# Rounding one of six value parts on GpSimd instead of VectorE in a quantised cross-attention

**Profiler page.** How to read it: one execution, slowest core, us unless ns; L and a number is a source line. 1 busy time by engine, 2 the same in 40 slices (tenths; PEclk the granted TensorE clock), 3 DMA queues, 4 the chain that set the end, 5 groups by cost and what they waited for, 6 DMA issues and landing times. The chain is left out here.

```text
span 1428.6 us, 18573 instructions; the slowest of 8 cores (1412.4 to 1428.6 us)
## 1 busy us (share of the span) xinstructions
PE 1212.9 (85%) x6723; PEld 796.1 (56%) x6723; DVE 1006.0 (70%) x1957; ACT 461.6 (32%) x718; POOL 514.4 (36%) x457
## 2 busy tenths in 40 slices
PE   4799989999999969997999999466777875898857
PEld 3475675675766748564666667234454562366622
DVE  3587685685786996378776669578999881677841
ACT  2132231232322312221322222135776790641011
POOL 2343343443444444233343343146445531051200
PEclk9999999999999999999999999888999898898979
DMA  8788989979677556224999946787778867998000
GB/s 226 224 233 189 262 228 237 244 228 264 162 204 187 148 136 192 59 79 116 288 261 277 284 111 177 114 272 257 246 253 281 291 215 196 307 300 262 1 4 5
DMA packets 201482, 286.54 MB, mean 201 GB/s; under 512 B 31592, under 2 KB 132456, under 8 KB 201264
## 3 DMA queue, kind: packets, MB, share of 16 engines
q1 hardware_dynamic: 187712, 259.12, 64.5%
q10 hardware_dynamic: 13680, 26.23, 5.8%
HBM read 219.61 MB, written 65.71 MB: 200 GB/s over the span
## 5 line engine op out<-in xcount | busy, mean ns | idle before, releaser
L335 PE MATMUL banks<-kv_w_hi,kv_ctxT_hi 128*128 128x512 f32 x808 | 339.8, 421 | 26.2 <-POOL kv_ctxT_lo L401 17.3
L335 PE MATMUL banks<-kv_w_hi,kv_ctxT_lo 128*128 128x512 f32 x808 | 320.4, 396 | 0.0
L335 PE MATMUL banks<-kv_w_lo,kv_ctxT_hi 128*128 128x512 f32 x808 | 320.1, 396 | 0.0
L416 POOL TENSOR_TENSOR kv_kn<-kv_kn,kv_ks 128x512 f32<-128x512 f32 (+1 forms) x101 | 105.9, 1049 | 380.7 <-DVE kv_kn L465 380.7
L335 PEld LDWEIGHTS banks<-kv_w_hi,kv_ctxT_hi 128*128 128x128 f32 x808 | 154.5, 191 | 91.3 <-issue 62.9
L394 ACT CAST kv_k<-kv_r 128x512 bf16<-128x512 f32 (+1 forms) x101 | 62.1, 615 | 384.5 <-DVE kv_r L473 384.5
L401 POOL TENSOR_TENSOR kv_ctxT_lo<-kv_ctxT,kv_ctxT_hi 128x512 fp32r<-128x512 f32 (+1 forms) x101 | 131.2, 1299 | 146.1 <-ACT kv_ctxT_hi L371 146.1
L335 PEld LDWEIGHTS banks<-kv_w_hi,kv_ctxT_lo 128*128 128x128 f32 x808 | 154.1, 191 | 35.9
L335 PEld LDWEIGHTS banks<-kv_w_lo,kv_ctxT_hi 128*128 128x128 f32 x808 | 154.9, 192 | 28.2 <-issue 1.0
L1663 POOL TENSOR_TENSOR ca_values<-ca_values,ca_v_scale_inv 128x1088 f32<-128x1088 f32 (+1 forms) x48 | 118.6, 2475 | 116.0 <-DMA ca_values<-v_d 105.8
L457 DVE TENSOR_TENSOR kv_kn<-banks,kv_bias 128x512 f32<-128x512 f32 (+1 forms) x101 | 69.3, 686 | 106.2 <-PE banks L335 105.8
(11 more groups left out here) (400 smaller groups left out, 1899.2 us busy)
## 6 DMA issues: line engine op xcount, KB each, us to landing
kv_ctxT<-ctxT SPq DMA_DIRECT2D x50, 512.0 KB, 10.9
v_d<-kv_values SPq DMA_DIRECT2D x25, 1024.0 KB, 8.9
kA_d<-kv_k SPq DMA_DIRECT2D x50, 512.0 KB, 8.4
common<-ctxT SPq DMA_DIRECT2D x24, 1024.0 KB, 16.9
common<-ctx ACTq DMA_DIRECT2D x48, 512.0 KB
common<-kA_d SPq DMA_DIRECT2D x48, 512.0 KB, 6.0
ca_values<-v_d SPq DMA_DIRECT2D x40, 544.0 KB, 5.5
kB_d<-kv_k SPq DMA_DIRECT2D x25, 512.0 KB, 10.8
```

Of the source, the lines that this page charges most:

```text
L335: last = self.env.nc.tensor.matmul(bank, a[:, c, :], b[:, c, f], start=c == 0 and m == 0, stop=c == ND - 1 and m == 2)
L416: nc.gpsimd.tensor_tensor(heads, heads, repeat(self.ks[j % 2][0:n, 0, :].rearrange("p (h a) -> p h a", a=1), 2, HD), ALU.mult).then_inc(se ...
```

**Timings so far.**

| | before |
|---|---|
| time, median of 3 executions | 1431.61 us |
| the three executions | 1430.08, 1521.57, 1431.61 us |
| time of the profiled execution | 1430.31 us |
| its span on the slowest core (of 8: 1412.4 to 1428.6) | 1428.6 us |
| busy over the span: PE, VectorE, ScalarE, GpSimd | 1212.9, 1006.0, 461.6, 514.4 us |
| GpSimd's products of value parts (48) | 118.6 us, mean 2475 ns |
| VectorE's roundings of value parts (48) | 71.1 us, mean 1482 ns |
| score copies, roundings and the rest of VectorE between 945 and 1182 us | 207.9 us busy |

**Task.**

```python
kv = (cond @ Wkv + bkv).reshape(1, -1, 2, H, hd)
...
v = _fq_sym(v, axis=2)          # s = max|v| / 127 over the keys; clip(round(v / s)) * s
attn = jnp.einsum('bhqd,bhkd->bhqk', q, k)
attn = jax.nn.softmax(attn.astype(jnp.float32), axis=-1)
attn = _fq_unsigned(attn, axis=-1)
out = jnp.einsum('bhqk,bhkd->bhqd', attn, v)
```

**Patch.** Of the six parts of each pair, part 3 is rounded by GpSimd directly behind its own product of that part. The semaphore that counted roundings is split in two, one for each engine, and waits on both replace the waits on the one. VectorE waits for the pair before last to be finished ahead of every part and not of the first alone. GpSimd does so ahead of its rounding. The places at which VectorE rounds the other five stay, and so does the order in which SyncE issues loads.

```diff
+    POOL_ROUNDS = (3,)
...
+            def by_pool(n):
+                return n % NV in POOL_ROUNDS
+
+            def rounded(n):
+
+                return (vq_pool if by_pool(n) else vq_dve), sum(by_pool(m) == by_pool(n) for m in range(n + 1))
...
                         if n >= V_RING:
-                            sp.wait_ge(vq_ready, n - V_RING + 1)
+                            sp.wait_ge(*rounded(n - V_RING))
...
-                    sp.wait_ge(vq_ready, NV * NP)
+                    sp.wait_ge(*rounded(NV * NP - 1))
+                    sp.wait_ge(*rounded(NV * NP - 2))
...
                             nc.gpsimd.tensor_tensor(v_, v_, repeat(scale, 1, b - a), ALU.mult).then_inc(v_scaled, 1)
+                            if by_pool(n):
+                                pool.wait_ge(v_scaled, n + 1)
+                                if p >= 2:
+                                    pool.wait_ge(pv_done, (p - 1) * NCH)
+                                nc.gpsimd.tensor_scalar(vq[p % 2][:, a:b, :], v_, MAGIC, MAGIC, ALU.add, ALU.subtract).then_inc(vq_pool, 1)
...
-                        pe.wait_ge(vq_ready, p * NV + next(i for i, (_, b) in enumerate(V_PARTS) if b >= min(ts[-1] + 1, KT - 1)) + 1)
+                        part = p * NV + next(i for i, (_, b) in enumerate(V_PARTS) if b >= min(ts[-1] + 1, KT - 1))
+                        pe.wait_ge(*rounded(part))
+                        if part:
+                            pe.wait_ge(*rounded(part - 1))
...
                         n, (a, b) = p * NV + i, V_PARTS[i]
+                        if by_pool(n):
+                            return
                         dve.wait_ge(v_scaled, n + 1)
-                        if p >= 2 and i == 0:
+                        if p >= 2:
                             dve.wait_ge(pv_done, (p - 1) * NCH)
-                        nc.vector.tensor_scalar(vq[p % 2][:, a:b, :], vin[:, n % V_RING, 0:b - a, :], MAGIC, MAGIC, ALU.add, ALU.subtract).then_inc(vq_ready, 1)
+                        nc.vector.tensor_scalar(vq[p % 2][:, a:b, :], vin[:, n % V_RING, 0:b - a, :], MAGIC, MAGIC, ALU.add, ALU.subtract).then_inc(vq_dve, 1)
```

More of the change, by code:

```diff
@@ L1598, in cross_attention @@
             built, vmaxT_full, diag_ready, v_scale_full = sem("built"), sem("vmaxT_full"), sem("diag_ready"), sem("v_scale_full")
-            v_scale_ready, v_scaled, vq_ready = sem("v_scale_ready"), sem("v_scaled"), sem("vq_ready")
+            v_scale_ready, v_scaled = sem("v_scale_ready"), sem("v_scaled")
+            vq_dve, vq_pool = sem("vq_by_dve"), sem("vq_by_pool")
             s_full, s_out, exp_done = sem("s_full"), sem("s_out"), sem("exp_done")
```

**Estimate beforehand.** VectorE was taken as the tightest engine of the cross-attention stage, not alone beside DMA and TensorE. 7 to 11 us gained, 2 to 4 lost, net about -6.5 us: 1425 us predicted, range 1417 to 1434 us.

**Outcome.** Slower: a run takes 0.71% more time than it did.

The kernel became slower: 1449.32 us (median of 11 executions, 1436.35 to 1489.09) against 1433.48 us for the kernel before (also the median of 11). In some executions of either kernel the cores of one die show a lower granted clock and the time is some per cent longer; without these the ratio is 1.0071, 95% interval 1.0036 to 1.0106. That is a loss of 0.7%, small but clear of the noise. On the 1431.61 us that the prediction started from, that ratio is 1441.8 us. The forecast was 1425 us.

A forecast was written before the change was run, and what follows sets the result against it.

The forecast's parts named there:

- VectorE's relief: Cross-attention stage: eight roundings leave VectorE, 12 to 22 us; about half returns as waits, so 7 to 11 us gained.
- the 22 us: Upper price of the roundings removed from VectorE: 8 x 2.8 us, from part three of one pair, lasting 2.82 us.
- GpSimd's rounding at 2.5 us: Eight roundings added to GpSimd, estimated at 2.5 us each from its product of 2.5 us; no row had that shape.
- the rounding just fits the 2.55 us in which GpSimd sat idle: After product three GpSimd idled 2.55 us for a load; the added rounding was to fit into that gap.
- product four starts at most a microsecond later: In a pair, GpSimd's product after the added rounding was to be delayed by at most a microsecond.
- the slot of part three comes free about 3 us sooner: Slot of part three: free about 3 us sooner, so its reload and the key loads queued behind it issue sooner.
- perhaps 2 us each is lost in pairs 0 and 1: First two pairs, where VectorE rounds close behind GpSimd's products: perhaps 2 us lost in each.
- the 2 to 4 us that the sum took off in all: Total loss set against the gain, with roundings of parts two and four colliding a little more with GpSimd: 2 to 4 us.
- The other way: GpSimd's rounding takes 4 us or more; VectorE stands still 1 to 2 us per pair more than saved: 1442 us; no separate chance.

**Why the prediction was wrong.**

Times of the stage below are those of the cross-attention, from VectorE's reduction of the value scales to its first instruction behind the eight pairs, each the mean of the eight cores in one profiled execution. Its first stretch holds the roundings of pairs 0 and 1, its middle one part three of pairs 2 to 6, its last one part three of pair 7.

**The main cause.** The kernel became 0.7% slower (ratio 1.0071) because GpSimd's add-and-subtract of a value part (128x1088) takes 4.24 us, where VectorE's takes 0.73 us alone. The stage grew from 244.9 to 255.5 us. With GpSimd's instruction cut to one tile of 17 (0.43 to 0.79 us) at the same place in both engines' orders, the other 16 left at a constant, it took 237.0 us. So the length of the instruction costs about 18.5 us: 7.9 in the first stretch, 9.0 in the middle and 1.6 in the last. In pairs 0 and 1 VectorE rounds each part directly behind GpSimd's product of it, with a ring of three slots between them, and GpSimd's extra instruction goes nearly straight into the time: the wait for products there grew from 8.0 to 14.0 us and the stretch from 68.0 to 74.2 us. In pairs 2 to 6 it used up what VectorE gained by doing less: that stretch went from 146.4 to 148.4 us.

**That VectorE's relief is worth something: right in kind, its size not settled.** I had said that 12 to 22 us leave VectorE and about half of it returns as waits on TensorE and on loads, 7 to 11 us gained (half of 12 is 6 and not 7). With GpSimd's part made nearly free the stage was 7.9 us shorter, 7.0 of them in the middle (139.4 against 146.4 us). But the same kernel as a whole showed no gain (ratio 1.0049, 95% interval 0.9965 to 1.0133), the unchanged code of the stage took 241.6 us in another execution, and the cheap instruction also let the slot be reloaded sooner, 4.42 us after the start of product three against 7.17 us. Of the row that I had read for the 22 us: the rounding of 2.82 us ended at 1075.77 and GpSimd's product beside it at 1075.18, so the rounding outlasted the product by 0.6 us.

**The step that failed: GpSimd's rounding at 2.5 us.** I took it from GpSimd's product of the same shape. Alone it takes 3.91 us where the product takes 2.47, and 4.24 us in the changed kernel. The trace of the kernel before had GpSimd instructions nearer in kind, in a later stage: a multiplication by one constant took 0.53 us for 128x128, and a multiplication with addition, both scalars from a tile, 0.58 us for 128x256. By the element these give estimates of 4.5 us and 2.5 us for 128x1088, a spread that the sum had no room for. The Trainium skill, GPSIMD Engine Reference, Engine selection, puts GpSimd at about half VectorE's speed for two inputs and at "roughly line-rate" for one. Of the one-input instructions here, the plain cast agrees (1.09 us for 1088 elements); the addition (2.97 us) and the addition with subtraction (3.91 us) do not, and the measurement decides.

**That the rounding just fits the 2.55 us in which GpSimd sat idle, and product four starts at most a microsecond later: wrong by consequence.** From the start of product three to that of product four was 5.04 us (1067.66 to 1072.70) in the pair I read, and 6.80 us (1045.80 to 1052.60) in a pair of the changed kernel. Over pairs 2 to 6 of all cores the means are 4.40 and 6.94 us. With GpSimd rounding in these pairs alone, the middle stretch was 148.2 us against 146.4 us before: no gain for five roundings less. Over the same stretch in the kernel with all eight, VectorE's 25 roundings take 41.5 us, where 30 took 44.5 us; its five bias products take 7.5 us and not 3.9 us; and waits for products add 5.7 us where there was 0.1 us. VectorE is busy for 135.6 us of it, about as before (134.7 us).

**That the slot of part three comes free about 3 us sooner, and its reload with it: wrong.** In pairs 2 to 6 the reload was issued 6.91 us after the start of product three against 7.17 us before, 0.3 us sooner. In pairs 0 and 1, where VectorE had rounded at once, it was issued 3.3 and 2.2 us later (6.52 and 6.55 us against 3.27 and 4.32).

**That perhaps 2 us each is lost in pairs 0 and 1: right in kind, too small.** It was 6.2 us for the two, and GpSimd's rounding in pairs 0, 1 and 7 alone brought the stage to 251.9 us. In the kernel before, VectorE already waited 2 to 3 us at a time for GpSimd there (8.0 us over the stretch), which says that GpSimd has little slack in these pairs. More work on it then costs most of its length: 6.2 us for 2 x 3.9 us of rounding. Two pairs at 2 us are also 4 us by themselves, the upper end of the 2 to 4 us that the sum took off in all; and the middle of 7 to 11 less the middle of 2 to 4 is 6 and not 6.5. With 6 to 8 us taken off, the net gain shrinks to about 2 us; the rest of the miss is mostly the gain of the middle pairs that did not come.

**The other way, which I named and priced at 1442 us,** was a rounding of 4 us or more that makes VectorE stand for product four. The length came true, and the ratio of 1.0071 gives 1441.8 us on the time that I started from. That the figure is met so closely is luck: I had set 1 to 2 us of loss for each pair alike, and measured were about 3 us for each of the first two, 0.4 us for each of the middle five and 2.5 us for the last. The mechanism needs a correction too. The place in front of product four is not what decides: with the rounding moved behind the product of part five in pairs 0 and 1, product four started 3.1 to 3.6 us after product three again, and yet the first stretch took 77.1 us and the stage 258.0 us. There the slot's reload was issued 12.6 us after the start of product three and not 6.5 us. That the later reload is the reason fits, and was not tried by itself.

**What was not the cause:** the added waits and the second counter. With the waits in place and all rounding back on VectorE the stage took 244.1 us, and with both counters in use and GpSimd rounding one tile 237.0 us.

**Open:** the last stretch grew by 2.5 us, and by 2.2 with GpSimd rounding in pairs 0, 1 and 7 alone, mostly without a wait for GpSimd; I did not take it apart, and about 1 us of it is within what the kernels without GpSimd's rounding there differ by (30.2 to 31.4 us). How the loss of the first two pairs divides between GpSimd's own time, the later reload and the slowing of VectorE beside GpSimd was not tried apart either.

**What to carry to other kernels.**

An instruction moved to another engine has to be priced from a row of that engine, that operation and about that size, and where there is none, by a range from the nearest rows of its kind. A row of a different operation was off by 1.6 times here, and the length of eight instructions decided the sign: about 18.5 us in the stage, more than VectorE's relief was worth. Look first for the stretch in which the receiving engine already makes someone wait: there its added time costs most of its length. Then look at the stretches in which the relieved engine is the tight one, and ask whether the receiving engine's longer turn delays what the relieved one needs next. Moving the added work within the ring of three slots did not help here, since the slot was then held longer and its reload issued later.

**What the runs showed of the hardware.**

- GpSimd, VectorE idle, 128x1088 float32: copy to bfloat16 1.09 us; add of a constant 2.97 us; add and subtract 3.91 us, and 3.88 us with float32 output; product with a second tensor 2.47 us. So the addition of one constant took longer than the product with a second tensor.
- VectorE's add and subtract of the same data takes 0.73 us for either output type.
- A product of 128x1 on VectorE, 0.16 us when undisturbed, took 2.48 us when it started together with a GpSimd product, and its rounding of a part, 0.73 us alone, up to 3.04 us. Copies from PSUM kept their 1.21 us beside GpSimd.
